# Loads behind stores, moved rank products and earlier transposes in an expert stage

### Which function is being tuned?

```python
gate_scores = jax.nn.softmax(jnp.einsum('btd,ed->bte', x, Wg), axis=-1)
topk_val, topk_idx = jax.lax.top_k(gate_scores, 2)
topk_val = topk_val / (topk_val.sum(axis=-1, keepdims=True) + 1e-9)
comb = (one_hot(topk_idx, E) * topk_val[..., None]).sum(axis=-2)
for e in range(E):                      # E = 8
    h = jnp.einsum('btd,hd->bth', x, W1[e]) + b1[e]
    a, b = jnp.split(h, 2, axis=-1)
    out = out + (jnp.einsum('bth,dh->btd', a * sigmoid(b), Wo) + bo) * comb[..., e:e + 1]
```

### Which lines change?

The waits for the second group's scatters and its first four loads move behind the stores of tiles 33, 35, 37 and 38 of group 0. The ranks of sequences 0, 1, 2 and 4 come one step later. On TensorE the five unread products of `ident` before each rank go, and in the expert stage a rank stands behind its tile's products instead of ahead. The transposes of the next quad and the copy to its high part stand behind the first tile of a quad (`j % 4 == 0`) instead of the second; the low part stays behind the second. One scatter leaves the scan stage for the expert stage and the others there come earlier. Some norm statistics move behind the last tile, and there are more unread products near the start of the kernel.

```diff
--- before.py
+++ after.py
@@ -374,11 +374,13 @@
 
             return {0: 0, 1: i % 4, 2: i % 2, 3: 0}[stage]
 
-        SCATTER_AT = {14: ((0, 0),), 15: ((0, 1),), 16: ((0, 2),), 18: ((0, 3), (1, 0)), 19: ((1, 1),), 20: ((1, 2),),
-                      22: ((1, 3), (2, 0)), 23: ((2, 1),), 24: ((2, 2),), 26: ((2, 3), (3, 0)), 27: ((3, 1),),
-                      28: ((3, 2), (3, 3)), 30: ((4, 0),), 31: ((4, 1),)}
-        SCATTER_TILE = ((4, 2, 0), (4, 3, 2), (5, 0, 5), (5, 1, 9), (5, 2, 11), (5, 3, 13), (6, 0, 15), (6, 1, 17),
-                        (6, 2, 19), (6, 3, 21), (7, 0, 23), (7, 1, 25), (7, 2, 27), (7, 3, 29))
+        RANK_AT = (10, 10, 10, 9, 10, 9, 9, 9)
+        SCATTER_AT = {15: ((0, 0),), 16: ((0, 1),), 18: ((0, 2),), 19: ((0, 3), (1, 0)), 20: ((1, 1),), 22: ((1, 2),),
+                      23: ((1, 3), (2, 0)), 24: ((2, 1),), 26: ((2, 2), (2, 3)), 27: ((3, 0), (3, 1)),
+                      28: ((3, 2), (3, 3)), 31: ((4, 0),)}
+        SCATTER_TILE = ((4, 1, 0), (4, 2, 1), (4, 3, 3), (5, 0, 5), (5, 1, 7), (5, 2, 9), (5, 3, 11), (6, 0, 13), (6, 1, 15),
+                        (6, 2, 17), (6, 3, 19), (7, 0, 21), (7, 1, 23), (7, 2, 25), (7, 3, 27))
+        LATE_LOADS = {33: 0, 35: 1, 37: 2, 38: 3}
         GATE_END = CH * SEQS + 13
 
 
@@ -453,7 +455,6 @@
 
             def rows_ready(g):
 
-                sp.wait_ge(table_made, g + 1)
                 sp.wait_ge(cleared[g], 16 * (GROWS[g] // CLEAR))
                 for k in range(4):
                     sp.wait_ge(scattered[k], 2 * CH * 16 * (g + 1))
@@ -464,9 +465,13 @@
                 if n >= AHEAD:
                     sp.wait_ge(slotT_made, n - AHEAD + 1)
                 tiles = quad_tiles(g, q)
+                if q == 0:
+                    sp.wait_ge(table_made, g + 1)
                 _, firsts = nc.values_load_multi_w_load_instructions(
                     tile_rows[0:1, g, tiles[0]:tiles[0] + len(tiles)], engines=[mybir.EngineType.SP], min_val=0,
                     max_val=(GROWS[g] - P) * P, skip_runtime_bounds_check_because=IN_RANGE)
+                if q == 0:
+                    rows_ready(g)
                 for j, first in zip(tiles, firsts):
                     sp.dma_start(slot_z[n % AHEAD][:, j % 4],
                                  z_rows[g].rearrange("r d -> (r d)")[bass.ds(first, P * P)].rearrange("(p d) -> p d", d=P))\
@@ -479,16 +484,15 @@
                 sp.dma_start(g_rows[g][j * P:(j + many) * P, :].rearrange("(k p) d -> p k d", p=P),
                              slot_g[:, r % 8:r % 8 + many]).then_inc(slot_stored[r // 2 % 4], 16)
 
-            rows_ready(0)
             for n in range(AHEAD):
                 load_quad(n)
             for n, (g, q) in enumerate(QUADS):
                 for j in quad_tiles(g, q):
                     if j % 2 == 1 or j == GTILES[g] - 1:
                         store_pair(g, j - j % 2, 1 + j % 2)
-                    if j == min(4 * q + 2, GTILES[g] - 1) and n + AHEAD < len(QUADS):
-                        if QUADS[n + AHEAD] == (1, 0):
-                            rows_ready(1)
+                    if g == 0 and j in LATE_LOADS:
+                        load_quad(QUADS.index((1, LATE_LOADS[j])))
+                    if j == min(4 * q + 2, GTILES[g] - 1) and n + AHEAD < len(QUADS) and QUADS[n + AHEAD][0] == g:
                         load_quad(n + AHEAD)
 
             for i in range(SEQS - 1):
@@ -728,7 +732,7 @@
                 scatter(i, c)
                 if (i, c) == (4, 3):
                     res_power(1, SEQS - 1)
-                if (i, c) == (5, 0):
+                if (i, c) == (5, 1):
                     power(1, SEQS - 1)
             for t in range(4 * CH):
                 pool.wait_ge(g_made, GTILES[0] + 2 * t + 2)
@@ -737,7 +741,7 @@
                     res_power(2, 0)
                 if t == 12:
                     power(2, 0)
-                if t == 14:
+                if t == 13:
                     res_power(2, 1)
             power(2, 1)
             res_power(2, 2)
@@ -1026,7 +1030,7 @@
                     if g == 0 and 0 < j and j % 2 == 0 and NT + j // 2 - 1 < GATE_END:
                         gate(NT + j // 2 - 1, 0)
                     slot_tanh(GFIRST[g] + j)
-                    if j % 4 == 1 and n + 1 < len(QUADS):
+                    if j % 4 == 0 and n + 1 < len(QUADS):
                         slot_halves(n + 1)
                     if g == 1 and j - 2 in MOE_AT:
                         accT_copy(MOE_AT.index(j - 2), 6)
@@ -1404,7 +1408,7 @@
                         gate_logits(i, step)
                     if place == 2 and at == 8:
                         gate_picks(i)
-                    if place == 2 and at == 9:
+                    if place == 2 and at == RANK_AT[i]:
                         gate_rows(i, step)
                         gate_dests(i)
                     if place == 2 and at in (10, 11, 12) and i + 1 in (SPLIT, SEQS):
@@ -1738,19 +1742,20 @@
                         combine(MOE_AT.index(j))
                     if g == 1 and j - 5 in MOE_AT:
                         residB_tile(MOE_AT.index(j - 5))
-                    if g == 1 and j in (20, 28, 36):
+                    if g == 1 and j in (20, 28):
                         rbn_stats(2, (j - 20) // 8)
-                    if g == 1 and j in (21, 29, 37):
+                    if g == 1 and j in (21, 29):
                         rbn_aggr(2, (j - 21) // 8)
                     if g == 1 and j in (24, 33):
                         x_add(2, (j - 24) // 9)
-                    if g == 1 and j in (25, 34):
-                        bn_stats(2, (j - 25) // 9)
-                    if g == 1 and j in (26, 35):
-                        bn_aggr(2, (j - 26) // 9)
+                    if g == 1 and j == 25:
+                        bn_stats(2, 0)
+                    if g == 1 and j == 26:
+                        bn_aggr(2, 0)
                     if g == 1 and j == 29:
                         scales(2, 0)
             lo(2, 0, ZT_lo[0][:], ZT_hi[0][:])
+            stats(2, 1)
 
 
             def variants(i, par):
@@ -1827,6 +1832,7 @@
 
             variants(0, 0)
             scales(2, 1)
+            rstats(2, 2)
             dve.wait_ge(fillers, 7)
             for i in range(SEQS):
                 stageC(i, i % 2, last=i == SEQS - 1)
@@ -1922,18 +1928,16 @@
             def gate(step, place):
 
                 for i, at in gate_at(step):
-                    if place == at - 7 and at in (8, 9):
+                    if (place, at) in ((1, 8), (2, RANK_AT[i])):
                         if step < NT:
                             pe.wait_ge(yf_made, 2 * (step - 1))
                         else:
                             pe.wait_ge(resA_made, NT)
-                    if place == 2 and at == 9:
+                    if place == 2 and at == RANK_AT[i]:
                         last = i + 1 in (SPLIT, SEQS)
                         rank = bank(2)[:, 3 * P:3 * P + CH * EXPERTS]
                         total = bank(2)[:, 3 * P + CH * EXPERTS:3 * P + (CH + 1) * EXPERTS]
                         pe.wait_ge(lg_read, i + 1)
-                        for k in range(5):
-                            pe.matmul(bank(2)[:, 3 * P:4 * P], ident[:], ident[:], start=True, stop=True)
                         pe.wait_ge(pick_made, i + 1)
                         pe.matmul(rank, earlier[:], pickb[:].rearrange("p c e -> p (c e)"), start=True, stop=False,
                                   skip_group_check=True)
@@ -1973,7 +1977,7 @@
 
 
             pe.wait_ge(consts, 5)
-            keep_busy(22, 6)
+            keep_busy(30, 6)
 
             def dt_cum(b):
 
@@ -1997,6 +2001,8 @@
                 if i > 1:
                     pe.wait_ge(w1lo_made, i - 1)
                 pe.matmul(bank(i % 2), centre, w1[:, i, :], start=True, stop=False)
+                if i == 0:
+                    keep_busy(9, 6)
                 pe.wait_ge(bias_made, 5)
                 pe.matmul(bank(i % 2), one_hot[i // 4][:, i % 4], b1_hi, start=False, stop=False)
                 pe.matmul(bank(i % 2), one_hot[i // 4][:, i % 4], b1_lo, start=False, stop=True).then_inc(fold_made, 1)
@@ -2083,7 +2089,7 @@
 
             def ranks(step):
 
-                return sum(1 for i in range(SEQS) if CH * (i + 1) + 9 < step)
+                return sum(1 for i in range(SEQS) if CH * (i + 1) + RANK_AT[i] < step)
 
             def z_copies(step):
 
@@ -2233,16 +2239,16 @@
                         if j % 2 == 0:
                             gate(NT + j // 2 - 1, 0)
                             gate(NT + j // 2 - 1, 1)
-                        elif j > 2:
-                            gate(NT + j // 2 - 1, 2)
                     slot_h(GFIRST[g] + j, n, j, experts[j - 4 * q])
+                    if g == 0 and 2 < j and j % 2 == 1 and NT + j // 2 - 1 < GATE_END:
+                        gate(NT + j // 2 - 1, 2)
                     if g == 0 and j == 0:
                         outA(NT - 2, CH - 2)
```

(2 more changed lines are left out.)

### What does the profiler show before the change?

How to read it: one execution, slowest core, us unless ns; L and a number is a source line. 1 busy time by engine, 2 the same in 40 slices (tenths; PEclk the granted TensorE clock), 3 DMA queues, 4 the chain that set the end, 5 groups by cost and what they waited for, 6 DMA issues and landing times.

```text
span 589.1 us, 10982 instructions
## 1 busy us (share of the span) xinstructions
PE 492.0 (84%) x3085; PEld 401.5 (68%) x3085; DVE 455.8 (77%) x1742; ACT 305.4 (52%) x655; POOL 309.0 (52%) x349
## 2 busy tenths in 40 slices
PE   5999898899898988688767487698889999889991
PEld 2556786687776867567545275487778898778880
DVE  4676659999898899867645267778888988789974
ACT  4566777667657562144334243564455566445541
POOL 5852364735677667556541557447777233223432
PEclk9699999999999998879899889999999999989996
DMA  7602999900000001325436675312112000000111
GB/s 208 207 2 65 287 285 284 288 21 6 24 24 14 28 15 32 91 84 178 135 112 195 192 229 156 117 38 71 55 55 73 1 1 1 2 1 18 37 37 53
DMA packets 74213, 54.87 MB, mean 93 GB/s; under 512 B 5665, under 2 KB 69665, under 8 KB 74154
## 3 DMA queue, kind: packets, MB, share of 16 engines
q1 hardware_dynamic: 69034, 41.58, 23.9%
q0 software_dynamic: 5120, 12.59, 7.4%
HBM read 19.70 MB, written 34.45 MB: 92 GB/s over the span
## 4 chain that ended last, share of the span: by engine, by line
PE 34%; DVE 22%; issue 20%; POOL 12%; ACT 5%; another core or an unknown queue 3%; DMA 2%; SPq 1%; POOLq 0%; DVEq 0%; ACTq 0%
POOL z_rows L554 5%; PE ps L1902 4%; PE ps L1904 4%; PE ps L1903 3%; DVE X L1207 2%; POOL tails L702 2%; DVE rstats_t L1245 2%; POOL work L677 2%; DVE stats_t L1183 2%; PE ps L2387 2%; PE ps L2121 1%; PE ps L2296 1%; PE ps L2362 1%; PE ps L2316 1%
## 5 line engine op out<-in xcount | busy, mean ns | idle before, releaser
L567 POOL DMA_INDIRECT shared_buf<-g_rows,back x64 | 62.7, 980 | 43.5 <-DVE slot_g L1690 21.6
L554 POOL DMA_INDIRECT z_rows<-Z,dest x64 | 64.1, 1002 | 24.3 <-issue 16.2
L1690 DVE SCALAR_TENSOR_TENSOR slot_g<-half_tanh,ps 128x256 f32<-128x256 f32 x78 | 31.4, 416 | 40.1 <-issue 16.0
L1006 ACT ACTIVATE half_tanh<-ps 128x256 f32<-128x256 f32 x78 | 29.0, 384 | 61.4 <-PE ps L1904 45.3
L1902 PE MATMUL ps<-w_hi,ZT_hi 128*128 (+1 forms) x110 | 46.8, 426 | 16.8 <-DVE ZT_lo L1628 9.7
L820 ACT ACTIVATE Z<-X,shift,rstds 128x128 f32<-128x128 f32 x128 | 53.3, 484 | 12.3 <-DVE shift L1171 6.4
L539 POOL TENSOR_TENSOR rstds<-vars_t,mhalf 128x4 f32<-128x4 f32 (+1 forms) x24 | 31.4, 1307 | 48.4 <-DVE vars_t L1194 26.9
L544 POOL TENSOR_TENSOR res_rstd<-rvar,mhalf 128x4 f32<-128x4 f32 x24 | 25.2, 1050 | 42.7 <-DVE rvar L1262 42.7
L1904 PE MATMUL ps<-w_hi,ZT_lo 128*128 (+1 forms) x110 | 41.2, 375 | 0.0
L1903 PE MATMUL ps<-w_lo,ZT_hi 128*128 (+1 forms) x110 | 41.1, 374 | 0.0
L2121 PE MATMUL ps<-dtx,Edec 128*128 128x64 f32 x256 | 34.6, 279 | 7.4 <-DVE tails L1650 6.3
(11 more groups left out here) (359 smaller groups left out, 1583.7 us busy)
## 6 DMA issues: line engine op xcount, KB each, us to landing
z_rows<-zero SPq DMA_DIRECT2D x34, 512.0 KB, 6.7
g_rows<-slot_g SPq DMA_DIRECT2D x38, 256.0 KB
slot_zs<-z_rows SPq DMA_DIRECT2D x78, 64.0 KB
X<-in_x SPq DMA_DIRECT2D x4, 512.0 KB, 6.3
RES<-in_W1T SPq DMA_DIRECT2D x4, 512.0 KB, 5.2
out<-X SPq DMA_DIRECT2D x7, 256.0 KB, 2.3
z_rows<-Z,dest POOLq DMA_INDIRECT x64
shared_buf<-g_rows,back POOLq DMA_INDIRECT x64
```

Source lines behind the costliest of these rows:

```text
L554: pool.indirect_dma_start(z_rows[group(i)], bass.IndirectOffsetOnAxis(ap=dest[:, i, k, c:c + 1], axis=0), Zr[i % 4][:, c], None).then_inc( ...
L567: pool.indirect_dma_start(got[:, c, k], None, g_rows[group(i)], bass.IndirectOffsetOnAxis(ap=back[:, i, k, c:c + 1], axis=0))\
```

### How long did it take before?

| | before |
|---|---|
| median of runs | 585.7 us (581.17 to 588.31) |
| the profiled execution | 590.91 us, span 589.1 us |
| TensorE busy | 492.0 us (84%) |
| VectorE busy | 455.8 us (77%) |
| GpSimd busy | 309.0 us (52%) |
| ScalarE busy | 305.4 us (52%) |
| chain that ended last | PE 34%, DVE 22%, issue 20%, POOL 12%, ACT 5% |

### What was expected?

The prediction saw the change act mainly on the expert stage's first group, whose 39 slot tiles wait for TensorE, VectorE and stores. Gains of 4 + 2 + 2 + 1 = 9 us took 585.7 to about 577 us, range 568 to 587.

### What happened to the run time?

Run time went up by 1.1%.

The change makes the kernel slower by 1.1%: 592.2 us (median of 10 runs, 587.82 to 598.36) against 586.27 us (median of 10, 581.17 to 607.41). The ratio is 1.0112 with a 95% interval of 1.0066 to 1.0157.

A forecast was written before the change was run, and what follows sets the result against it.

The forecast's parts named there:

- the second group's loads behind the stores: Expert stage, first group: stores held behind the SP queue's wait for the second group's scatters; moving its loads gives 4 us.
- the unread products: Before the eight ranks: three sets fall into the expert stage, half at most on the path, 2 us; five count for nothing.
- the earlier transposes: Expert stage: they attack TensorE's idle time before a quad's first tile, up to 3.63 us; 2 us for all quads.
- one scatter fewer in the scan stage: Scan stage: with statistics moved off VectorE and the longer warm-up, it brings perhaps 1 us.
- the sum's treatment of the scan stage: Scan stage: the five sets of unread products there run beside a chain of GpSimd work and count for nothing.
- The other side: Second group's first load lands late, later ranks hold the scan stage: near 590 us; 0.06 for slower by over 2%.
- The longer warm-up: Near the kernel's start: part of perhaps 1 us, together with one scatter fewer and statistics moved off VectorE.

### Why was the prediction wrong?

The forecast was 577 us with a range of 568 to 587 us; the change takes 592.2 us. The change is 1.1% slower, so it also went the other way than forecast. The forecast had four gains: 4 us for the second group's loads behind the stores, 2 us for the unread products, 2 us for the earlier transposes, and 1 us for one scatter fewer in the scan stage and lesser things.

**The step that failed** is the sum's treatment of the scan stage. It counted that stage as untouched but for one scatter fewer, with GpSimd's work there as a chain beside TensorE: it looked at how much work GpSimd had, and not at where in its order the moved work stood. The stage was not untouched but 6.2 and 8.8 us longer in two traces (169.0 us before, 175.2 and 177.8 us after), more than all the gains elsewhere. The main cause of the measured outcome is this: the new table of scatters puts two of them into the step that ends with the power, the reciprocal root that GpSimd computes for the norm ahead of the experts and that VectorE waits for. GpSimd works in order, the four transfers of two scatters stand 1.26 us apart, and VectorE's waits for the power rise from 1.4 to 10.2 us in the scan stage, two of them 3.5 us each. TensorE has little to do meanwhile, and its clock falls: 0.53 over the 11 us after one such gap. With the new steps of ranks and scatters as the only edit of the kernel before, the waits were 10.2 us as well and the stage took 185.2 us. With the whole change and only the power put ahead of the scatters, VectorE's waits for it are gone from the list, the scan stage took 171.0 us, and the kernel took 581.48 us (578.06 to 586.44) where the change took 596.62 us (589.94 to 600.78) beside it. That is 1.8% by the ratios. In two traces that start alike it is 4.7 us, 0.8%, so the scan stage does not account for all of the 1.8%. The clock at the start, which differs from trace to trace, may hold the rest; that is not shown.

The Trainium skill, "TensorE: Matmul & The Clock Gate", Part 1: The HAM clock gate, says that the array's default state is throttled and that activity releases it. The fall after the gap agrees with that, with 0.53 after 5 us in which TensorE was busy for 2.21 us. The 52 us at 0.51 that are told at the end, in which the profile calls TensorE busy throughout, do not.

**The other side** was named as a late first load of the second group and later ranks that hold the scan stage, with a time near 590 us, and had no chance of its own; the 0.06 stood for slower by over 2%. The measured time falls in the middle class, within 2%, which had 0.64, but outside the range. Both halves of the rival appeared. The late load cost TensorE 2.7 us in one wait, and the scan stage was held, though by the power behind the scatters: with the ranks as late as in the change and only the power put first, most of the loss was gone. The path was seen and its weight was not, for want of a look at which GpSimd operation VectorE waits for.

**The unread products** were taken as free in the scan stage and as 2 us in the expert stage. They were not free there. With the ranks and scatters at their old steps and no products, TensorE waited 8.3 us for the experts picked (the ranks' operand) instead of 2.7 us and ran at half clock for 10 us in one place, and the scan stage took 172.0 us instead of 168.6; the kernel took 587.09 us without products and 581.64 us with. In the expert stage their removal gave more than was forecast: 3.8 us with the kernel before as the rest (127.5 to 123.7 us), and 2.9 us with late loads and early transposes (124.8 to 121.9 us). They were not the main cause. Put back into the whole change, the clock from the third period of the scan stage on was 0.85 (0.87 without them), the stage took 185.3 us, and the kernel 600.27 us: beside the new tables they cost time.

**The loads behind the stores and the earlier transposes**, 4 and 2 us, gave less than was forecast. They always went together in these runs, with the moved norm statistics, so the split was not measured. With the scan stage's work as before, the expert stage fell by them from 127.5 to 124.8 us with products and from 123.7 to 121.9 us without: 2.7 and 1.8 us for both terms, where 6 us was forecast. These are single traces, and the two of the change itself differ by 3.2 us in this stage. The mechanism was there: VectorE's waits for stores, 8.3 us before, are gone from all six traces with late loads, and TensorE's waits for low parts in the first group fell from 8.2 to 4.3 us. But other waits took their place, VectorE's for ScalarE's tanh with 28.6 us after 15.7 us, and the first group took 62.8 us after 62.7 us, and 62.8 to 65.9 us over the six traces against 61.3 to 63.3 us over the three without late loads. The gain came in the second group instead, which took 58.5 to 60.7 us in the six traces with late loads and 62.4 to 65.0 us in the three without. The evidence for the term was also misread: the wait of 14.7 us on the SP queue was that for the first group's scatters, ahead of the expert stage, and remained at 13.8 us. Only the gap of 8.26 us in the chain was the second group's.

**The longer warm-up**, a part of the last 1 us, shows no gain. In the first trace of the change the scan stage begins 5.7 us earlier than before, at 89.1 us, but so it does in the kernel before with only the unread products ahead of the ranks taken out, and so with the short warm-up. In the change's second trace it begins at 96.3 us.

### What carries over to other kernels?

Before moving work on an engine that serves its queue in order, look at what stands behind it and who waits for that: here two scatters of 5 us in front of a power of 1.04 us held VectorE for 3.5 us, and TensorE's clock was 0.53 for 11 us behind it. Put the short operation that others wait for ahead of the long ones, as soon as its operand is there. Unread products are judged by the wait that they fill: with the old steps they stood in a wait and the half-clock stretch behind it was absent; with the new ones, where VectorE's waits for TensorE were 5.8 us already, these rose to 12.8 us.

### What did the runs show of the hardware?

The granted clock at the start differs from trace to trace. The kernel before has 0.54 from 17 to 32 us, and the kernel before without the unread products ahead of the ranks, identical up to there, has this:

```profile
17.00:32.00 15.00, 14.72 (x80) 8.99 (x80) 12.81 (x55) 11.03 (x27) 13.04 (x26) 1.00 0.48 164
```

The first mark of the scan stage (GpSimd's first power for the residual's norm) comes at 94.8 us in the one and 89.1 us in the other. With only the new ranks and scatters, which also changes nothing there, TensorE stayed down much longer:

```profile
17.00:69.00 52.00, 52.00 (x153) 31.79 (x153) 26.52 (x103) 21.49 (x46) 19.10 (x36) 0.51 0.13 44
```

The profile calls TensorE busy for all 52 us, and still the clock is not given back; the first mark came at 111.1 us. Why it stays down is not known from these runs. A longer warm-up does not rule it out: the second trace of the change has 0.53 from 36 to 54 us. A stage's length is for this reason a better thing to compare between two traces than the span.
